# Embedding tower with pairwise bilinear products: 24 of every 100 work items turned over and summed by ScalarE

### What is the reference?

```python
e = jnp.stack([tbl_0[ids[:, 0]], ..., tbl_39[ids[:, 39]]], axis=1)      # (512, 40, 64)
p = e[:, rowidx]                                                        # i of each pair, i < j
q = e[:, colidx]                                                        # j of each pair
z = jnp.einsum('bie,fie,bif->bi', p, param, q)                          # (512, 780)
h = jnp.concatenate([z, dense_ctx], axis=1)                             # (512, 796)
h = jnp.maximum(h @ W_top1 + b_top1, 0.0)                               # 512 wide
h = jnp.maximum(h @ W_top2 + b_top2, 0.0)                               # 256 wide
y = h @ W_top3
```

### What was edited?

For couples 7 to 18, the products with fields 0 to 7 (couples 0 to 3) are made in another way, by 24 of the 100 items of a pass ("B" items, two for each couple, one for each 128 samples). There the embeddings are the stationary matrix and the pair matrices the moving one, so the samples lie on partitions and the features along a row. VectorE multiplies by the gathered rows of fields 0 to 7, which are kept as they came (`kept`), into a ring `b_prod` of four, and ScalarE sums each stretch of 64 with a copy that accumulates into one column of `z_cols` (step R, 16 an item, two items behind). Near the end TensorE transposes `z_cols` as two blocks, and ScalarE and VectorE split them (step C). The other 76 items ("F") stay as they were. B items stand from item 14 to about item 94 of a pass, at even distances. The dense columns are loaded into `z_cols`. The first layer's weights are loaded by GpSimd's queue after the gathers, in four parts through two buffers, and split from item 150 on, where before one load and all four splits stood at item 100. The gather ring has 10 couples instead of 16, the ring of `prod` 7 instead of 8. The pair matrices are loaded in as many chunks of the same size.

```diff
+PASS_BT = BT // PASSES
+B_GROUPS = [(c, 0) for c in range(7, 19)]
+ROW_COUPLES = 4
+FIRST_B, LAST_B = 14, 94
+
+
+def items_of_a_pass():
+    f = []
+    for c in range(1, COUPLES):
+        turned = [m + x for group, m in B_GROUPS if group == c for x in range(4)]
+        ms = [m for m in range(c - c % 2) if m not in turned]
+        f += [("F", ((c, c, m, m), (c, c, m + 1, m + 1))) for m in ms[::2]]
+        if c % 4 == 3:
+            f.append(("F", ((c - 2, c - 2, c - 3, c - 3), (c, c, c - 1, c - 1))))
+            f.append(("F", ((c - 3, c - 2, c - 3, c - 2), (c - 1, c, c - 1, c))))
+
+    b = [("B", (c, m, i)) for c, m in B_GROUPS for i in range(PASS_BT)]
+    total, items = len(f) + len(b), []
+    for i in range(total):
+        come = max([max(max(s[:2]) for s in x[1]) for x in items if x[0] == "F"], default=0)
+        taken = sum(x[0] == "B" for x in items)
+        due = taken < len(b) and (LAST_B - FIRST_B) * taken <= len(b) * (i - FIRST_B) and b[taken][1][0] <= come
+        items.append(b[taken] if due else f.pop(0))
+    return items
...
+CHUNK = 8
+CHUNKS = (2 * NF + 4 * len(B_GROUPS)) // CHUNK
...
+ZF = -(-4 * NF // 64)
+Z_WINDOWS = 16
+DENSE_COL = 16 * len(B_GROUPS)
+ZC = -(-(DENSE_COL + DENSE) // P)
+ZB = ZF + ZC
...
-WEIGHT_RING, G_RING, PROD_RING = 6, 16, 8
-SESSION, BEHIND = 4, 2
+WEIGHT_RING, G_RING, PROD_RING, B_RING = 6, 10, 7, 4
+SESSION, BEHIND, SUM_BEHIND = 4, 3, 2
 LEAD = 7
-W1_AT = 100
+W1_AT = 150
...
-STARVED, EARLY_GROUPS = 7, 12
+STARVED, EARLY_GROUPS = 9, 12
...
+        (sums if kind(n) == "F" else late).append(n)
+        while late and n >= late[0] + SUM_BEHIND:
+            steps.append(("R", late.pop(0)))
+        if len(sums) >= SESSION and n >= sums[SESSION - 1] + BEHIND:
+            steps += [("S", x) for x in sums[:SESSION]]
+            sums = sums[SESSION:]
+            if EARLY_GROUPS <= groups < len(GROUPS) and group_at(min(n + LEAD, ALL_ITEMS - 1)) >= groups:
                 steps.append(("T", groups))
                 groups += 1
-    return steps + [("S", q) for q in range(sums, ALL_ITEMS)]
-
-
-def build(nc, tables, ids, chunks, w1, ident, sel, dense_sel, dense, b1, w2, b2, w3, out):
+            elif groups == len(GROUPS) and turned < ZC - 1:
+                steps.append(("C", turned))
+                turned += 1
+    return steps + [("R", x) for x in late] + [("S", x) for x in sums] + [("C", x) for x in range(turned, ZC)]
...
+        kept = sb("kept", [P, BT, 2 * ROW_COUPLES * EMB])
+        gathered = sb("gathered", [P, G_RING, PASS_BT, 2 * EMB])
         e_pairs = sb("e_pairs", [P, COUPLES, BATCH])
-        weights = sb("weights", [P, WEIGHT_RING, 2 * CHUNK * P])
+        weights = sb("weights", [P, WEIGHT_RING, CHUNK * P])
         prod = sb("prod", [P, PROD_RING, 2, 2, HALF])
-        w1_raw = sb("w1_raw", [P, W1_CHUNKS, 2 * H1])
+        b_prod = sb("b_prod", [P, B_RING, 2, 8, EMB])
+        z_cols = sb("z_cols", [P, BT, ZC * P])
+        w1_raw = sb("w1_raw", [P, 2, 2 * H1])
...
                 if c == WEIGHT_RING:
-                    sp.dma_start(w1_raw[:], w1).then_inc(w1_in, 16)
-                    sp.dma_start(dsel_sb[:], dense_sel).then_inc(mlp_in, 16)
-                    sp.dma_start(dense_sb[:], dense).then_inc(mlp_in, 16)
+                    sp.dma_start(z_cols[:, :, DENSE_COL:DENSE_COL + DENSE], dense).then_inc(dense_in, 16)
...
+            nc.gpsimd.memset(z_cols[:, :, DENSE_COL + DENSE:], 0.0).then_inc(z_zeroed, 1)
             pool.wait_ge(ids_in, 16)
...
+            for c in range(2):
+                pool.dma_start(w1_raw[:, c, :], w1[:, c, :]).then_inc(w1_in[c], 16)
             for c in range(W1_CHUNKS):
                 pool.wait_ge(w1_hi_done, c + 1)
-                nc.gpsimd.tensor_tensor(w1_lo[:, c, :], w1_raw[:, c, :], w1_hi[:, c, :].bitcast(f32), ALU.subtract)\
+                nc.gpsimd.tensor_tensor(w1_lo[:, c, :], w1_raw[:, c % 2, :], w1_hi[:, c, :].bitcast(f32), ALU.subtract)\
                   .then_inc(w1_lo_done, 1)
+                if c + 2 < W1_CHUNKS:
+                    pool.wait_ge(w1_lo_done, c + 1)
+                    pool.dma_start(w1_raw[:, c % 2, :], w1[:, c + 2, :]).then_inc(w1_in[c % 2], 16)
...
+                elif what == "R":
+                    (c, m, i), b = PASS[n % ITEMS][1], b_count(n) - 1
+                    bt, col = PASS_BT * (n // ITEMS) + i, 16 * B_GROUPS.index((c, m))
+                    act.wait_ge(prod_done, n + 1)
+                    for x in range(16):
+                        part = b_prod[:, b % B_RING, x // 8, x % 8, :]
+                        last = nc.scalar.activation(part, part, ACT.Copy, accum_out=z_cols[:, bt, col + x:col + x + 1])
+                    last.then_inc(summed, 1)
+                elif what == "C":
+                    act.wait_ge(turned, n + 1)
+                    nc.scalar.copy(z_hi[:, ZF + n, :], psum[:, E_BANK, :]).then_inc(zc_hi_done, 1)
...
+                elif what == "M":
+                    b, (c, m, i), p = b_count(n) - 1, PASS[n % ITEMS][1], n // ITEMS
+                    dve.wait_ge(u_done, n + 1)
+                    for x in range(m, m + 4):
+                        dve.wait_ge(kept_in[ROW_COUPLES * p + x], 16 * 2 * PASS_BT)
+                    if b >= B_RING:
+                        dve.wait_ge(summed, b - B_RING + 1)
+                    bt, u = PASS_BT * p + i, item_bank(n)
+                    e = kept[:, bt:bt + 1, P * m:P * (m + 4)].to_broadcast([P, 2, 4 * P])
+                    nc.vector.tensor_tensor(b_prod[:, b % B_RING].rearrange("q o j f -> q o (j f)"), psum[:, u:u + 2, :], e,
+                                            ALU.mult).then_inc(prod_done, 1)
...
+            def multiply_b(n):
+                ring, at = item_ready(n)
+                c, _, i = PASS[n % ITEMS][1]
+                bt = PASS_BT * (n // ITEMS) + i
+                for o in range(2):
+                    rows = slice(EMB * o, EMB * (o + 1))
+                    last = nc.tensor.matmul(psum[:, item_bank(n) + o, :], e_pairs[rows, c, P * bt:P * (bt + 1)],
+                                            weights[rows, ring, at:at + 4 * P], start=True, stop=True)
+                last.then_inc(u_done, 1)
...
+            def turn_sums(n):
+                if n == 0:
+                    pe.wait_ge(e_done, len(GROUPS))
+                    pe.wait_ge(z_zeroed, 1)
+                    pe.wait_ge(dense_in, 16)
+                else:
+                    pe.wait_ge(zc_lo_done, n)
+                c, m = B_GROUPS[min(8 * n + 7, len(B_GROUPS) - 1)]
+                pe.wait_ge(summed, b_count(ITEMS * (PASSES - 1) + PASS.index(("B", (c, m, PASS_BT - 1)))))
+                for bt in range(BT):
+                    last = nc.tensor.transpose(psum[:, E_BANK, P * bt:P * (bt + 1)], z_cols[:, bt, P * n:P * (n + 1)],
+                                               ident_sb[:])
+                last.then_inc(turned, 1)
...
+            order = [*range(ZF, ZB), *range(ZF)]
+            for b in order:
```

More of the change, by code:

```diff
@@ L13 @@
 HALF = BATCH // 2
[L21 to L29, removed]
-PASSES = 2
-ALL_ITEMS = PASSES * ITEMS
-LAST_COUPLE = [max(max(s[:2]) for s in SLOTS[2 * i:2 * i + 2]) for i in range(ITEMS)]
-CHUNK = 4
-CHUNKS = ITEMS // CHUNK
@@ L35 @@
-ZT = 64
-ZB = -(-NT // ZT)
+PASSES = 2
+PASS_BT = BT // PASSES
[19 more added lines that the diff above has]
+    return items
@@ new lines, with places @@
+PASS = items_of_a_pass()
+ITEMS = len(PASS)
+ALL_ITEMS = PASSES * ITEMS
+F_ITEMS = [i for i, x in enumerate(PASS) if x[0] == "F"]
+B_ITEMS = [i for i, x in enumerate(PASS) if x[0] == "B"]
+NF, NB = len(F_ITEMS), len(B_ITEMS)
+CHUNK = 8
+CHUNKS = (2 * NF + 4 * len(B_GROUPS)) // CHUNK
+def places():
+    place, groups, fill, hole = [], {}, 0, None
+    for kind, x in PASS:
+        size = 2 if kind == "F" else 4
+        if kind == "B" and x[:2] in groups:
+            place.append(groups[x[:2]])
+        elif kind == "F" and hole is not None:
+            place.append(hole)
+            hole = None
+        else:
+            if fill % CHUNK + size > CHUNK:
+                hole = fill
+                fill += 2
+            place.append(fill)
+            fill += size
+            if kind == "B":
+                groups[x[:2]] = place[-1]
+    assert hole is None and fill == CHUNK * CHUNKS
+    return place
@@ L37 @@
+PLACE = places()
+FIRST_USE = [min(i for i in range(ITEMS) if PLACE[i] // CHUNK == c) for c in range(CHUNKS)]
+LAST_USE = [max(i for i in range(ITEMS) if PLACE[i] // CHUNK == c) for c in range(CHUNKS)]
+ZF = -(-4 * NF // 64)
[3 more added lines that the diff above has]
+ZB = ZF + ZC
 W1_CHUNKS = -(-ZB // 2)
-Z_WINDOWS = ZT // 4
-DENSE_ROW = 2 * ((NT % ZT) // 4)
 def pair_index(i, j):
     return i * (2 * FIELDS - i - 1) // 2 + j - i - 1
-def tile(t):
-    s = SLOTS[t // 2]
-    return 2 * s[t % 2] + t % 2, s[2 + t % 2]
@@ L72, in item_bank, with kind, f_count, b_count @@
     return 2 * (n % U_SLOTS)
+def kind(n):
+    return PASS[n % ITEMS][0]
+def f_count(n):
```

(177 more changed lines are left out.)

38 lines of the change are left out of this document (17 added, 21 removed).

### What did one profiled run look like?

The page is one execution under the profiler, slowest core; times in us unless marked ns, Lnnn a source line. Parts: engine busy times, 40 slices in busy tenths (PEclk is TensorE's granted clock), DMA queues, the critical chain, the costliest instruction groups (busy, mean ns, idle before and its releaser), DMA issues.

```text
span 356.8 us, 7770 instructions
## 1 busy us (share of the span) xinstructions
PE 327.7 (92%) x3400; PEld 228.1 (64%) x3400; DVE 239.8 (67%) x217; ACT 25.3 (7%) x50; POOL 160.9 (45%) x168
## 2 busy tenths in 40 slices
PE   0158699999999999999999999999999999999996
PEld 0025366667677776767676767677676767766863
DVE  0014368788778888788778788787978879783010
ACT  1000000000000000000150010100000000000010
POOL 5777777777777777777777870000000000000000
PEclk9999789999999999999999999999999999999998
DMA  7515634243434434344334332231313220000000
GB/s 225 189 26 175 237 96 137 86 146 92 138 102 132 123 111 144 86 145 121 111 87 147 89 113 90 90 117 61 120 61 119 89 90 2 2 2 2 0 0 0
DMA packets 13711, 34.79 MB, mean 98 GB/s; under 512 B 4192, under 2 KB 4448, under 8 KB 13552
## 3 DMA queue, kind: packets, MB, share of 16 engines
q1 hardware_dynamic: 8560, 29.06, 23.5%
q0 software_dynamic: 5120, 5.25, 7.2%
HBM read 34.30 MB, written 0.00 MB: 96 GB/s over the span
## 4 chain that ended last, share of the span: by engine, by line
PE 87%; POOL 6%; DMA 3%; issue 3%; DVE 1%; ACT 0%
PE psum L296 50%; PE psum L311 25%; POOL gathered L202 6%; PE psum L280 3%; DMA gathered<-in_tbl,ids_sb 2%; PE psum L345 2%; PE psum L337 2%; PE psum L339 2%; PE psum L338 2%; DVE prod L253 1%; PE psum L352 1%; DMA ids_sb<-in_idx 1%; PE psum L318 0%; ACT e_pairs L217 0%; ACT e_pairs L235 0%
## 5 line engine op out<-in xcount | busy, mean ns | idle before, releaser
L253 DVE TENSOR_TENSOR prod<-psum,e_pairs 128x1024 f32<-128x1024 f32 x200 | 231.6, 1217 | 82.9 <-PE psum L296 82.9
L296 PE MATMUL psum<-e_pairs,weights 64*128 64x256 f32 x1600 | 192.4, 390 | 2.5 <-ACT e_pairs L217 1.5
L296 PEld LDWEIGHTS psum<-e_pairs,weights 64*128 64x128 f32 x1600 | 152.3, 190 | 37.3 <-issue 18.9
L202 POOL DMA_INDIRECT gathered<-in_tbl,ids_sb x160 | 151.3, 946 | 50.9 <-issue 48.2
L311 PE MATMUL psum<-prod,sel_sb 128*32 128x256 f32 x1600 | 99.1, 385 | 3.3 <-DVE prod L253 3.3
L311 PEld LDWEIGHTS psum<-prod,sel_sb 128*32 128x32 f32 x1600 | 46.3, 110 | 48.6 <-DVE prod L253 20.9
L280 PE MATMUL psum<-ident_sb,gathered 128*128 128x128 f32 x80 | 15.8, 308 | 20.0 <-DMA gathered<-in_tbl,ids_sb 20.0
L280 PEld LDWEIGHTS psum<-ident_sb,gathered 128*128 128x128 f32 x80 | 8.7, 148 | 30.7 <-issue 30.7
L217 ACT COPY e_pairs<-psum 128x256 f32<-128x256 f32 (+1 forms) x27 | 12.8, 475 | 181.6 <-PE psum L280 181.6
L225 ACT CAST z_hi<-psum 128x256 fp32r<-128x256 f32 x14 | 5.2, 372 | 120.5 <-PE psum L311 114.5
L264 DVE TENSOR_SCALAR e_pairs<-psum,b_sb 128x512 f32<-128x512 f32 x2 | 1.5, 750 | 17.7 <-PE psum L339 17.7
(11 more groups left out here) (13 smaller groups left out, 13.2 us busy)
## 6 DMA issues: line engine op xcount, KB each, us to landing
weights<-in_chunks SPq DMA_DIRECT2D x50, 512.0 KB
gathered<-in_tbl,ids_sb POOLq DMA_INDIRECT x160, 2.5
w_raw<-in_w SPq DMA_DIRECT2D x1, 2048.0 KB, 10.3
w_sb<-in_w SPq DMA_DIRECT2D x1, 512.0 KB, 8.5
ids_sb<-in_idx SPq DMA_DIRECT2D x1, 80.0 KB, 1.9
ident_sb<-in_ident SPq DMA_DIRECT2D x1, 64.0 KB, 2.1
dense_sb<-in_dense SPq DMA_DIRECT2D x1, 32.0 KB, 8.5
sel_sb<-in_sel SPq DMA_DIRECT2D x1, 31.0 KB, 3.1
```

Source lines behind the costliest of these rows:

```text
L202: pool.indirect_dma_start(out=gathered[:, n % G_RING, i, k % 2, :], out_offset=None, in_=tables[k], in_offset=bass.IndirectOffsetOnAxis(ap ...
L253: nc.vector.tensor_tensor(prod[:, n % PROD_RING].rearrange("q o j b -> q j o b"), u, e, ALU.mult)\
L296: last = nc.tensor.matmul(psum[:, item_bank(n) + o, HALF * j:HALF * (j + 1)], weights[rows, c % WEIGHT_RING, at:at + P], e_pairs[rows, SLO ...
```

### What were the times without the change?

| what | value |
|---|---|
| time, median of 3 | 356.15 us (355.53 to 356.21) |
| the profiled execution, its own time | 358.9 us |
| its span in the profile | 356.8 us |
| TensorE busy | 327.7 us, 92% |
| VectorE busy | 239.8 us, 67% |
| ScalarE busy | 25.3 us, 7% |
| GpSimd busy (issuing gathers) | 160.9 us, 45% |
| granted TensorE clock, mean | 0.986 |
| multiplications L296 | 1600 records, 192.4 us |
| selector sums L311 | 1600 records, 99.1 us |

### What happened to the run time?

New time over old: 1.0408, so slower.

The changed kernel took 371.4 us (median of 4, 369.97 to 372.93) beside 356.0 us before: a ratio of 1.0408, 95% interval 1.0362 to 1.0454. The forecast was 339 us (330 to 358), faster. The profiled execution took 369.97 us, with a span of 368.2 us and a mean granted clock of 0.98; the four executions had 0.971 to 0.980.

The account below looks back on a forecast made before the run. TensorE was taken to set the pace from about 50 us on: 356.2 - 22.3 (selector sums) + 2 (VectorE stalls) + 1 (end work) + 2 (ScalarE stalls) = 339 us, range 330 to 358.

Parts of the forecast that it names:

- selector sums saved: On TensorE, 48 of the 200 items lose their selector sums at 0.465 us each, taking 22.3 us off the path.
- stalls by VectorE: VectorE's products, 1.16 us an item against TensorE's mean of 1.26 us, fit with little slack; 2 us of stalls added.
- work at the end: Moving the first layer's weight load and turning the two new column blocks costs TensorE about 1 us at the end.
- stalls by ScalarE: Embedding copies for couples 8 to 13, copied one item ahead or less, stand behind ScalarE's sums; 2 us added.
- the turned multiplications are not dearer: On TensorE, turned-over multiplications stream as many columns, 2 x 512 instead of 4 x 256, so stay at 0.91 us.
- ScalarE's sums: 3.4 us an item: ScalarE's 16 sums of 64 elements take 212 ns each, 3.4 us per turned item, one coming every 4.2 us.
- the rival, with a dear read-out of the accumulator: Each ScalarE read-out is its own 162 ns instruction: 6.0 us a turned item, about 408 us; slower had chance 0.17.
- one of the couples that the forecast named: Couples 8 to 13, whose embeddings ScalarE copies for TensorE one item ahead or less; 2 us of stalls for them.

### Why was the prediction wrong?

The main cause of the measured outcome is that the change put TensorE's sessions of four selector sums out of step with the blocks of 16 items, whose sums share one PSUM bank until ScalarE and VectorE split it. That cost 21.9 us. The step that failed is a term put at nothing: the forecast added 356.2 - 22.3 + 2 + 1 + 2 = 339 us (selector sums saved, stalls by VectorE, work at the end, stalls by ScalarE), and took over the order of the sums as it was, without looking at what the constant of the early flush (`STARVED` 7 to 9) does to it. In the changed kernel TensorE comes to the first sum of a new block directly behind the last sum of the old one, and stands until ScalarE has copied the block and VectorE has made its low part: nine waits, 19.9 us, where the kernel before has none. With only the list of steps altered, so that sessions and blocks agree, the changed kernel took 349.6 us instead of 371.4, against 356.7 us for the kernel before timed with it: 2.0% faster (interval 1.6 to 2.3%) instead of 4.1% slower. And the kernel before with only its sessions shifted by two items took 379.8 instead of 356.7 us. In the kernel before, the split of a block is hidden under the 3.65 us of multiplications that follow a session.

Point by point:

- *48 items lose their selector sums, 22.3 us off TensorE's path.* Right, and the turned multiplications are not dearer. With sessions in step, ScalarE's sums left out and VectorE's products halved, so that TensorE waits little for either (1.3 us for products), the kernel took 332.2 us; the forecast without its stalls was 356.2 - 22.3 + 1 = 334.9 us. An estimate for most of the difference: a run of multiplications takes about 0.2 us beyond 0.86 us an item (3.65 us for four), and that kernel has 41 runs where the one before has 52. So the rest of the change (smaller rings, the later load of the weights, sessions three items behind instead of two), which was not tried by itself, leaves little to explain.
- *VectorE fits, with 2 us of stalls.* Wrong in size, because a mean was taken for a limit. VectorE's 1.16 us is below the mean item of 1.26, but within a run of multiplications TensorE needs only 0.865 us an item, and the three PSUM slots carry it for about four items: the fifth and sixth of a run took 1.1 us each. Before, nearly every run had four; now most have five or six. With sessions in step and ScalarE's sums left out, halving VectorE's products took the time from 342.65 to 332.2 us, ratios 0.961 and 0.932 to their own kernels before: about 10 us where 2 had been set.
- *ScalarE's sums: 3.4 us an item, 2 us of stalls; the rival, with a dear read-out of the accumulator, 6.0 us an item and 408 us.* The rival was right that the accumulator is read out by an instruction of its own (188 ns, one for each sum). It was wrong that it costs its full length: ScalarE's timeline, below, shows a new sum every 0.24 us, 3.9 us an item. ScalarE is busy 57% of the span and does not set the pace. It costs by its order, as the forecast said, but more than its 2 us: the split of a block, or a copy of embeddings for TensorE, stands behind up to 7.64 us of sums, two items' and not one's. Leaving the sums out gave 6.9 us with sessions in step and 12.0 us with sessions out of step. With sessions in step the largest part that the trace shows is one place: TensorE waited 3.31 us for the copy of couple 11, one of the couples that the forecast named, and the 8 and 32 records behind it took 2.08 and 3.62 us where 1.13 and 1.93 are usual.
- *Slower, with a chance of 0.17.* That chance was given for ScalarE at 6.0 us an item. The kernel was slower for another reason, so the chance is no credit to the forecast.

ScalarE's timeline in the changed kernel, two sums with their read-outs and the start of a third:

```profile
99.81 0.24 ACT L336 ACTIVATE b_prod<-b_prod 128x64 f32<-128x64 f32 x1
99.96 0.19 ACT L336 ACTIVATION_READ_ACCUMULATOR b_prod<-b_prod 128x1 f32 x1
100.05 0.24 ACT L336 ACTIVATE b_prod<-b_prod 128x64 f32<-128x64 f32 x1
100.20 0.19 ACT L336 ACTIVATION_READ_ACCUMULATOR b_prod<-b_prod 128x1 f32 x1
100.29 0.24 ACT L336 ACTIVATE b_prod<-b_prod 128x64 f32<-128x64 f32 x1
```

The chain of waits in the changed kernel at another block end, where TensorE stood for 2.24 us:

```profile
245.48 7.64 ACT b_prod L336 x64
253.12 0.27 ACT z_hi L343
253.39 0.02 issue
253.41 0.44 DVE z_lo L387
```

The terms together: 332.2 us with little in the way, about 10 us for the PSUM slots, 6.9 us for ScalarE's order and 21.9 us for the shift make 371. Those parts are differences between kernels taken one after the other, so they add up by construction, and what belongs to two causes at once is in the last one.

Part of what the shift costs with ScalarE's sums present is very likely TensorE's clock. The stretches of the changed kernel behind its waits of 3.67, 2.24 and 4.09 us (columns: stretch, length, PE, PEld, DVE, ACT and POOL busy, granted clock, DMA share, GB/s):

```profile
160.00:180.00 20.00, 16.33 (x142) 10.63 (x142) 11.83 (x12) 9.66 (x75) 9.77 (x11) 0.83 0.31 98
240.00:260.00 20.00, 17.75 (x150) 10.68 (x148) 14.38 (x14) 16.07 (x123) 1.77 (x1) 0.91 0.26 83
320.00:340.00 20.00, 18.08 (x177) 12.24 (x178) 12.00 (x12) 6.20 (x45) 0.00 (x0) 0.91 0.01 2
```

In these the clock was for a time at its lower level, 1.2 instead of 2.4 GHz: four records of a turned multiplication took 2.08 us behind the wait at 166.88 us and 1.02 us elsewhere. What is missing to a full clock in them is (0.17 + 0.09 + 0.09) x 20 = 7 us, an upper bound for what it cost, since TensorE also stood in part of that time. With sessions in step the wait of 3.31 us had such a stretch behind it too (0.83 from 70 to 90 us). With the sums left out and the shift kept, no wait for the split of a block was over 1.6 us and the whole trace has a granted clock of 1.00. That the waits caused the falls was not tried by itself, and another wait of 2.24 us, which ended at 101.48 us, had none behind it (1.00 from 100 to 120 us).

### What carries over to other kernels?

When a schedule groups work in sessions and hands over in blocks, check that a session never crosses a block end: here the hand-over was free only where other work of the same engine stood between the last of one block and the first of the next. A constant that moves the start of a grouping can shift it for the whole kernel. A mean rate below another engine's does not show that it fits: compare the rates within the longest run between two syncs with the depth of the ring between the engines; and an engine that was 57% busy here still delayed whatever short step stood behind a long one in its queue.

### What did the runs show of the hardware?

An accumulating copy of 64 elements on ScalarE is two instructions, 242 and 188 ns long, but a pair follows every 0.24 us, since each starts about 0.1 us before the other ends. The Trainium skill, page "ScalarE: Activation LUTs", section "What ACT_TABLE_LOAD costs", says that back-to-back ACTIVATEs overlap by about 93 ns. In the timeline above no ACTIVATE directly follows another, but it shows an overlap of that size between an ACTIVATE and a read-out, 99.81 + 0.24 against a next start of 99.96, and between a read-out and an ACTIVATE, 99.96 + 0.19 against 100.05. The same page, the Trainium skill's "ScalarE: Activation LUTs", gives in that section 186 ns and 0.833 ns an element for an ACTIVATE with immediate scale and bias, which makes an estimate of 239 ns for 64; the row has 242.

A hand-over of a 128x256 block of sums from TensorE over ScalarE (a copy of 0.37 us) and VectorE (a subtraction of 0.42 us) back to TensorE cost TensorE about 1.6 us where nothing hid it and ScalarE's queue was empty: nine waits of 14.3 us in all with the sums left out, 13 of 19.1 us in the kernel before with its sessions shifted.
